# Scaling the queries of chunks 3 to 7 with one VectorE product instead of eight ScalarE operations

## The edit

For chunks 3 to 7 of a batch, `scale_q` on ScalarE (eight operations of 128x128 elements with a scale per partition) is replaced by `scale_rest` on VectorE, one product of 128x1024 elements with `cvec` broadcast along the tokens. VectorE issues it in stages 0 to 4, behind the mask of chunk g+2. Chunks 0 to 2 are scaled as before. The new semaphore `e_qr` counts the new products, and `e_q` now counts three chunks per batch.

```diff
@@ scalar engine, stage loop
                 if g + 2 < C:
                     keys_out(g + 2)
-                if c + 3 < CB:
-                    scale_q(b, c + 3)
@@ vector engine
             def scale_out(b):
                 dve.wait_ge(a_c, b + 1)
                 if b > 0:
-                    dve.wait_ge(e_q, CB * b)
+                    dve.wait_ge(e_q, 3 * b)
...
+            def scale_rest(b, c):
+                q_ = qs[:, c // 2, :, P * (c % 2):P * (c % 2) + P]
+                dve.tensor_tensor(q_, q_, cvec[:].unsqueeze(2).broadcast_to([P, HP, P]), ALU.mult).then_inc(e_qr, 1)
@@ vector engine, stage loop
                 if c < CB - 2:
                     mask(g + 2)
+                if c + 3 < CB:
+                    scale_rest(b, c + 3)
@@ tensor engine, scores(g)
-                pe.wait_ge(e_q, g + 1)
+                if g % CB < 3:
+                    pe.wait_ge(e_q, 3 * (g // CB) + g % CB + 1)
+                else:
+                    pe.wait_ge(e_qr, 5 * (g // CB) + g % CB - 2)
```

More of the change, by code:

```diff
@@ L200, in build @@
         s_mx, s_croot, s_mm, s_exp, s_rows = sem("s_mx"), sem("s_croot"), sem("s_mm"), sem("s_exp"), sem("s_rows")
-        e_q0, e_q, r_slot, r_pad = sem("e_q0"), sem("e_q"), sem("r_slot"), sem("r_pad")
+        e_q0, e_q, e_qr, r_slot, r_pad = sem("e_q0"), sem("e_q"), sem("e_qr"), sem("r_slot"), sem("r_pad")
         c_m = [sem("c_m0"), sem("c_m1")]
```

## The program it belongs to

```python
qn = jnp.max(jnp.linalg.norm(q, axis=-1), axis=-1)[..., None, None]
kn = jnp.max(jnp.linalg.norm(k, axis=-1), axis=-1)[..., None, None]
q = LIM * q / qn
k = LIM * k / kn
kv = jnp.cumsum(k[..., :, None] * v[..., None, :], axis=2)
num = A0 * jnp.cumsum(v, axis=2) + A1 * jnp.einsum('bhnd,bhnde->bhne', q, kv)
ksum = jnp.cumsum(k, axis=2)
den = A0 * jnp.arange(1, n + 1) + A1 * jnp.einsum('bhnd,bhnd->bhn', q, ksum)
return num / den[..., None]
...
x = x + attention(xn) + experts(xn)
```

## The kernel as it stood

| | before |
|---|---|
| runs | 1240.76, 1244.84, 1248.43 us |
| median | 1244.84 us |
| span of the profiled execution | 1242.8 us |
| TensorE matmuls busy | 1160.1 us (93%) |
| VectorE busy | 898.1 us (72%) |
| ScalarE busy | 716.8 us (58%) |
| GpSimd busy | 322.8 us (26%) |
| share of the chain that ended last: PE, DVE, ACT | 81%, 10%, 1% |

### Profiler output for the unedited kernel

One profiled execution on the slowest core, in us unless ns is written; L12 is line 12 of the kernel. 1 busy time (PEld: TensorE's weight loads), 2 busy tenths in 40 slices (PEclk: granted clock), 3 DMA queues, 4 the chain that ended last, 5 costly groups with the idle time before them and its releaser, 6 DMA issues.

```text
span 1242.8 us, 58424 instructions
## 1 busy us (share of the span) xinstructions
PE 1160.1 (93%) x24428; PEld 1034.6 (83%) x24429; DVE 898.1 (72%) x2511; ACT 716.8 (58%) x1700; POOL 322.8 (26%) x459
## 2 busy tenths in 40 slices
PE   6899999999999999999999999999997999999990
PEld 5688888878887888788888878887887999999990
DVE  6888778877887787788878878877883444444445
ACT  5576566646765665656466656656553555555550
POOL 4000111111111111111111111132472555545551
PEclk9999999999999999999999999999997999999995
DMA  7000000000000000000000000001235777777788
GB/s 245 1 4 6 12 12 12 14 12 12 15 12 12 12 17 12 12 12 13 14 12 15 12 12 15 14 21 54 61 105 184 263 266 272 261 270 265 261 299 338
DMA packets 58759, 107.56 MB, mean 87 GB/s; under 512 B 8944, under 2 KB 29552, under 8 KB 58544
## 3 DMA queue, kind: packets, MB, share of 16 engines
q1 hardware_dynamic: 48096, 81.09, 18.9%
q0 software_dynamic: 9152, 19.06, 4.7%
q10 hardware_dynamic: 1296, 4.19, 0.8%
HBM read 28.67 MB, written 24.45 MB: 43 GB/s over the span
## 4 chain that ended last, share of the span: by engine, by line
PE 81%; DVE 10%; issue 3%; POOL 2%; DMA 2%; ACT 1%; SPq 0%; DVEq 0%; POOLq 0%; ACTq 0%
PE bank L1283 12%; PE bank L1285 10%; PE bank L1284 10%; PE bank L1457 8%; PE bank L1569 7%; PE bank L1383 6%; PE bank L1435 5%; PE bank L1322 4%; PE bank L1420 4%; PE bank L1409 4%; PE bank L1369 3%; PE bank L1446 2%; DVE qs L871 2%; PE bank L1401 2%; POOL sorted_tokens L570 1%
## 5 line engine op out<-in xcount | busy, mean ns | idle before, releaser
L515 POOL COPY xn<-meta 128x2 f32<-128x2 f32 x128 | 26.7, 209 | 657.5 <-PE bank L1420 292.8
L1240 DVE TENSOR_TENSOR aT<-bank,aT 128x256 f32<-128x256 f32 (+1 forms) x213 | 90.2, 423 | 146.0 <-ACT aT L786 140.9
L615 POOL DMA_INDIRECT expert_rows<-yt,wdi x142 | 137.3, 967 | 142.5 <-ACT yt L792 120.3
L659 ACT ACTIVATE kn<-bank 128x512 f32<-128x512 f32 x128 | 69.5, 595 | 145.5 <-PE bank L1369 145.5
L1283 PE MATMUL bank<-xTh,Wh 128*128 128x256 f32 x512 | 152.5, 298 | 0.6 <-DVE xs L865 0.6
L677 ACT ACTIVATE qs<-qs,cvec 128x128 f32<-128x128 f32 x480 | 146.1, 394 | 0.2 <-DVE cvec L920 0.2
L1284 PE MATMUL bank<-xTh,Wl 128*128 128x256 f32 x512 | 145.7, 285 | 0.0
L1285 PE MATMUL bank<-xTl,Wh 128*128 128x256 f32 x512 | 145.6, 284 | 0.0
L1283 PEld LDWEIGHTS bank<-xTh,Wh 128*128 128x128 f32 x512 | 98.6, 193 | 47.8 <-issue 44.7
L519 POOL DMA_INDIRECT sorted_tokens<-xn,slot x128 | 124.8, 975 | 52.1 <-POOL xn L515 49.8
L1283 PE MATMUL bank<-xtTh,cw 128*128 128x256 f32 (+1 forms) x426 | 132.3, 311 | 2.1 <-issue 1.8
(11 more groups left out here) (216 smaller groups left out, 2683.7 us busy)
## 6 DMA issues: line engine op xcount, KB each, us to landing
cw<-guh SPq DMA_DIRECT2D x71, 352.0 KB
cw<-gul SPq DMA_DIRECT2D x71, 352.0 KB
xt<-sorted_tokens SPq DMA_DIRECT2D x71, 132.0 KB, 2.2
er<-expert_rows SPq DMA_DIRECT2D x15, 512.0 KB, 7.0
xa<-in_x SPq DMA_DIRECT2D x8, 512.0 KB, 10.4
out<-xa ACTq DMA_DIRECT2D x7, 512.0 KB, 5.8
gu<-in_gate_up_w SPq DMA_DIRECT2D x8, 352.0 KB, 3.4
expert_rows<-yt,wdi POOLq DMA_INDIRECT x142, 2.3
```

What stands on the lines that cost most here:

```text
L615: pool.indirect_dma_start(ys_d, bass.IndirectOffsetOnAxis(ap=wdi[:, q:q + 1], axis=0), yt[:, q, :], None).then_inc(f_sc[q], 16)
L1240: last = dve.tensor_tensor(a_, bank[1 + FT * s + t][0:k, W:2 * W], a_, ALU.mult)
```

## On the chip

New time over old: 1.009, so slower.

| | before | after |
|---|---|---|
| median of 5 runs | 1244.84 us | 1254.74 us |
| lowest and highest | 1240.76, 1248.43 us | 1252.00, 1256.98 us |
| ratio of after to before | | 1.009, 95% interval 1.0061 to 1.0118 |
| span of the profiled execution | 1242.8 us | 1249.2 us |
| TensorE, VectorE, ScalarE busy | 1160.1, 898.1, 716.8 us | 1160.1, 930.9, 625.4 us |

What follows compares the result with a forecast made beforehand. The prediction took TensorE to bound the kernel where the change acts. It added about 6 us of stalls to 1244.8 us for 1251 us, less a little where VectorE catches up: 1250 us, range 1240 to 1263 us.

Steps and rivals of the forecast that it cites:

- TensorE bounds, and ScalarE's 98 us bring nothing: Where the change acts: TensorE is busy almost throughout, so removing about 98 us of ScalarE scaling returns practically nothing.
- A product takes 1.216 us, like the bias sum of the same shape: On VectorE: each 128x1024 product costs 1.216 us, so 40 add about 49 us, five (6.1 us) per batch.
- Idle time of VectorE pays first: On VectorE: products first eat idle time ahead of the reciprocals (28.2 us in 180) and the masks (0.66 us).
- The residual sum has 0.87 us to spare, so 0.35 us is exposed at the scores: Next stage: scores need the residual sum's bank, 0.87 us of delay is free, and one product exceeds that by 0.35 us.
- 0.35 us in two or three stages of seven batches, 6 us: In the seven batches with fills: a 0.35 us stall in two or three stages of each, about 6 us.
- The last batch has no fills and hides its products: In the last batch: without fills, its products are hidden, so no stall was counted there.

## Looking back

### Why the prediction was right in direction and roughly in size, and where its steps missed

The stages are those of a batch, and a stage's length is the time between the head transposes that close the stage in front and its own.

- **The main cause, stated outright.** The kernel became 0.9% slower (1254.74 us against 1244.84 us) because the new product of 1.216 us makes VectorE late for the heads of the next stage, and TensorE's outer products wait for the PSUM banks that these heads free. In batches 0 to 6 this happens in stages 2 and 4 only. With the product only in stages 1 and 3, which stand in front of them, the kernel was 0.71% slower than before; with it only in stages 0, 2 and 4, 0.12% slower, with an interval that holds zero. With all five products kept and only the 2.7 us routing chain `place_rest` moved out of stage 3, stage 4 fell from 14.60 to 13.86 us, its length before the change.
- **Two conditions come together in stages 2 and 4.** A chain of small routing operations stands between the product and their heads (`choose_first`, about 2 us, in stage 1; `place_rest` in stage 3). And a transpose of x takes one bank between heads and outer products, so that the outer products want the bank of the last heads. Stage 5 has the second without a chain: VectorE waited 1.26 us before its heads, now 0.57 us, and the stage kept its 13.4 us. Stage 3 has a chain of 2.2 us without the second: its heads end 0.72 us later, and it kept its 13.31 us. That the chain is needed is shown for stage 4 by the run that moved it; for stage 2, and for the transposes of x, it is argued from the timelines and the order of the banks.
- **"TensorE bounds, and ScalarE's 98 us bring nothing": right.** With the scaling of chunks 3 to 7 left out on both engines the kernel took 1240.39 us beside 1240.49 us for the kernel before. TensorE had no idle time in stages 2 to 4 of the batch looked at. It did wait for ScalarE elsewhere, for the squares of the fills: 8.0 us in seven waits between 150 and 860 us before the change and 8.1 us after it. All seven stand in stage 7, which held none of the moved scaling, so the freed time does not reach them.
- **"A product takes 1.216 us, like the bias sum of the same shape": right.** All 40 took 1.214 to 1.219 us in the trace. The Trainium skill's page "VectorE: DVE Perf Modes", section "The TRN2 errata — SBUF-src ops pay a fixed extra latency per instruction", gives an fp32 `tensor_tensor` add of N elements (N+151)/0.96 ns; an estimate by it for 1024 elements per partition is 1224 ns, and the trace of this multiplication agrees within 1%.
- **"Idle time of VectorE pays first": right for the sum, not for the stages that matter.** The 28.2 us ahead of the reciprocals that the prediction counted on is an average over all stages. In batch 3 it stood in stages 5 (1.26 us) and 6 (1.43 us), and only 0.17, 0.07 and 0.03 us of it in stages 2, 3 and 4. Between 180 and 820 us it fell to 21.2 us, by 7 us:

```profile
L938 DVE RECIPROCAL rden<-bank 128x4 f32<-128x4 f32 x178 | 22.2, 166 | 21.2 <-PE bank L1427 18.8
```

- **What took up the rest of a product.** The heads of stage 4 end only 0.83 us later within their stage (7.69 us after its start instead of 6.86 us), not 1.22 us. The four evictions behind the product of stage 3 took 2.47 us in the timeline after against 2.82 us before, as their banks were filled by then. Little is left after that: a second product of 49 us in all cost about 45 us, the first 11 us by the ratio.
- **"The residual sum has 0.87 us to spare, so 0.35 us is exposed at the scores": the wrong wait.** The residual sum stood later in the same queue, but in stage 4 after the change it ended 8.67 us after the stage began, and the scores began at 9.10 us, so it never held them. The tighter one was the heads before it: already before the change they ended at 6.86 us, 0.22 us after the outer products had begun at 6.64 us. The second half of these wants the last banks of the heads. With the heads at 7.69 us the outer products took 1.67 us from first to last start instead of 0.95 us. So 0.72 of the 0.83 us was exposed, and the spare time was about 0.1 us and not 0.87 us.
- **"0.35 us in two or three stages of seven batches, 6 us": near by luck, two errors that offset.** The loss was larger, but in fewer stages: two, with means of 0.28 us (stage 2) and 0.58 us (stage 4), 6.1 us in the profile, by a wait that the prediction did not have. The forecast slowdown of 5 to 6 us was a little over half of the 9.9 us measured, and the profile puts 3.1 us of the loss in the last batch, where nothing was forecast.
- **"The last batch has no fills and hides its products": wrong.** It took 86.1 us instead of 83.0 us. Its stages are only 7 to 14 us long, and the whole choice of experts stands in its stage 0, behind the product. With ScalarE scaling this batch again it took 82.5 us, and the kernel was 0.39% slower than before instead of 0.9%. In all four profiles without a product in stage 0 of the last batch (the kernel before, ScalarE scaling this batch, no scaling, product in stages 1 and 3 only) its stage 1 took 12.26 or 12.27 us, in those with it 13.41 us or more. These 1.15 us are the product's.
- **What stays open.** The other 2 us of the last batch are not assigned. Its stage 4 grew from 9.66 to 11.15 us, of which TensorE waited 0.64 us for the heads, but the same stage took 10.81 us with no product in the batch. The irregular gaps there are as large as what would be measured. In stage 2 of batch 3 only 0.24 of the 0.74 us is the wait at the outer products. The rest is a longer run of the scores, 1.71 instead of 1.22 us, with a gap for which the trace shows no cause. In stage 2 the scores took 1.16 to 1.83 us with the change and 1.16 to 1.32 us before it.

### What to carry to other kernels

Before work is moved to an engine off the critical path, follow that engine's queue from the new operation to the first result for which the bounding engine waits, and take the smallest margin on the way, not that of the result one thinks of first. Here it was about 0.1 us, and average idle time hid it: two of five equal products carried most of the cost, and three were free in the main batches. Ask also which bank, in the order of the program, the waiting product really wants. Relieving ScalarE gained nothing, as no wait of TensorE ended on the moved scaling; and once VectorE's queue was nearly full, the next 49 us of work cost about 45 us.

### What the runs showed that was not expected

- The cost of VectorE's load is strongly bent: 49 us of products cost 11 us, the next 49 us cost about 45 us.
- Stage 3 had the product and a routing chain in front of it like stages 2 and 4, with its heads 0.72 us later, and cost nothing; by the bank order of the program its outer products do not want the last heads' bank.
- Moving one chain of routing operations by two stages, with nothing else changed, made the changed kernel's stage 4 as short as before and brought the whole from 0.9% to 0.36% slower than before.
